# Sparse attention and two-expert routing in one launch: more of the attention loop written out, with the first quarter's routing spread over it

**Profile.** One profiled execution on the slowest core, in us unless ns is written; L12 is line 12 of the kernel. 1 busy time (PEld: TensorE's weight loads), 2 busy tenths in 40 slices (PEclk: granted clock), 3 DMA queues, 4 the chain that ended last, 5 costly groups with the idle time before them and its releaser, 6 DMA issues.

```text
span 815.0 us, 19484 instructions
## 1 busy us (share of the span) xinstructions
PE 677.8 (83%) x5770; PEld 618.4 (76%) x5773; DVE 550.0 (67%) x1880; ACT 418.0 (51%) x1056; POOL 422.8 (52%) x452
## 2 busy tenths in 40 slices
PE   2449999999988693371399999999999999999994
PEld 1438888888878563271299999999989999999994
DVE  8837566668876679652667676777777677676553
ACT  2626566556676442241455554555465565554551
POOL 2077777777765358777403443345434443434334
PEclk8559999999989975556599999999999999999998
DMA  9892455155221212539723234331433433212211
GB/s 293 271 246 71 115 146 141 51 136 144 85 86 35 91 66 76 166 133 296 262 79 111 68 119 137 105 110 60 147 104 110 125 126 114 66 59 78 67 59 49
DMA packets 90095, 97.82 MB, mean 120 GB/s; under 512 B 10028, under 2 KB 79030, under 8 KB 89901
## 3 DMA queue, kind: packets, MB, share of 16 engines
q1 hardware_dynamic: 71548, 62.39, 25.6%
q0 software_dynamic: 18480, 34.66, 13.6%
HBM read 81.85 MB, written 31.13 MB: 139 GB/s over the span
## 4 chain that ended last, share of the span: by engine, by line
PE 73%; DVE 6%; ACT 6%; issue 6%; POOL 4%; DMA 3%; SPq 1%; POOLq 0%; DVEq 0%; ACTq 0%
PE psE L1503 15%; PE psY L1294 9%; PE psE L1505 8%; PE psH L1493 8%; PE psH L1492 8%; PE psH L1494 7%; PE psQ L1283 4%; PE psQ L1304 4%; PE codes L1257 2%; PE psT L1266 2%; POOL expert_in L543 2%; PE psH L1476 2%; PE psL L1334 2%; ACT xT L1584 1%; DVE stats L674 1%
## 5 line engine op out<-in xcount | busy, mean ns | idle before, releaser
L514 POOL DMA_INDIRECT nbr<-xn_rows,idx x160 | 164.2, 1026 | 94.4 <-issue 80.2
L1503 PE MATMUL psE<-w_parts,h_hi 128*128 128x512 f32 x552 | 202.3, 400 | 0.0
L1746 ACT ACTIVATE z_all<-psH,b1T 128x384 f32<-128x384 f32 x192 | 112.2, 584 | 163.8 <-PE psH L1494 163.8
L1197 DVE TENSOR_TENSOR h_lo<-z_all,h_hi 128x384 fp32r<-128x384 f32 x192 | 106.6, 558 | 95.9 <-ACT h_hi L1747 91.5
L1505 PE MATMUL psE<-w_parts,h_lo 128*128 128x256 f32 x552 | 154.7, 280 | 0.0
L599 POOL DMA_INDIRECT out<-y_out,tok_now x72 | 74.3, 1032 | 112.0 <-DVE y_out L1173 96.0
L1492 PE MATMUL psH<-x_hi,w_hi 128*128 128x384 f32 (+2 forms) x384 | 125.5, 327 | 3.9 <-DVE x_lo L1152 2.2
L1493 PE MATMUL psH<-x_lo,w_hi 128*128 128x384 f32 (+2 forms) x384 | 126.1, 328 | 0.0
L1494 PE MATMUL psH<-x_hi,w_lo 128*128 128x384 f32 (+2 forms) x384 | 125.4, 327 | 0.0
L1503 PEld LDWEIGHTS psE<-w_parts,h_hi 128*128 128x128 f32 x552 | 103.8, 188 | 18.9
L1747 ACT ACTIVATE h_hi<-psH,b1T 128x384 fp32r<-128x384 f32 x192 | 111.1, 579 | 0.0
(11 more groups left out here) (351 smaller groups left out, 1117.1 us busy)
## 6 DMA issues: line engine op xcount, KB each, us to landing
w_raw<-in_L_ffn_W SPq DMA_DIRECT2D x16, 1024.0 KB, 5.9
x_in<-expert_in SPq DMA_DIRECT2D x25, 390.0 KB, 4.5
adj_even<-in_adj SPq DMA_DIRECT2D x4, 2048.0 KB
late<-in_adj SPq DMA_DIRECT2D x4, 2048.0 KB
expert_in<-pad_row SPq DMA_DIRECT2D x8, 520.0 KB, 5.8
x_all<-in_x SPq DMA_DIRECT2D x4, 1024.0 KB, 8.9
xn_rows<-z_all SPq DMA_DIRECT2D x4, 1024.0 KB
out<-x_all SPq DMA_DIRECT2D x4, 1024.0 KB, 5.4
```

The costliest lines, as they stand in the source:

```text
L514: pool.indirect_dma_start(nbr[:, u * K + k, :], None, xn_rows, bass.IndirectOffsetOnAxis(ap=idx[:, u, k:k + 1], axis=0), bounds_check=ROW0 ...
L1197: dve.tensor_tensor(h_lo[:, hc, :], h_f[:, hc, :], h_hi[:, hc, :].bitcast(F32), ALU.subtract).then_inc(hl_ready, 1)
L1503: pe.matmul(psE[:, q, :], h_hi[:, hc, m], w2_parts[:, b, hc].rearrange("p s c -> p (s c)"), start=(hc == 0), stop=False)
L1746: act.activation(h_f[:, hc, :], psH[:, hc % RING, 0:T], ACT.Relu, bias=b1T[:, e * HC + hc:e * HC + hc + 1])
```

**Old kernel.**

| what | before |
| --- | --- |
| median of 3 runs | 815.25 us (815.08 to 818.34) |
| time of the profiled execution | 816.69 us |
| its span in the trace | 815.0 us |
| mean granted clock of TensorE | 0.893 |
| PE busy | 677.8 us (83%) |
| DVE busy | 550.0 us (67%) |
| ACT busy | 418.0 us (51%) |
| POOL busy | 422.8 us (52%) |

**Computes.**

```python
def gnn(n, adj):                      # n: layernorm(x)
    scores = where(adj.T, (n @ Wq.T) @ (n @ Wk.T).T, -1e30)
    attn = where(adj.T, softmax(scores, axis=1), 0)
    return attn @ (n @ Wv.T)
x = x + gnn(layernorm(x), adj)
def ffn(n):                           # n: layernorm of the new x
    p = softmax(n @ W_router); topk_p, topk_i = top_k(p, 2); topk_p /= topk_p.sum(-1)
    return sum(combine[:, e] * (relu(n @ W1[e] + b1[e]) @ W2[e] + b2[e]) for e in range(8))
x = x + ffn(layernorm(x))
```

**Change tried.** Twenty tiles are written out in place of twelve. The sums of the first quarters begin eight tiles earlier, with pauses; the first quarter is normalised and turned at one tile of rows for each attention tile; its choice of experts moves from the tile before the last to tile 26, and its places from the last tile to tile 28. Seven of the second quarter's eight tiles of rows are normalised in the last seven attention tiles. Each quarter has its own home, so no quarter waits for another's scatter. The sync engine waits for the packed rows' two scatters to the experts alone, and not for their store to the output. The ranks of the third quarter go ahead of the packed query on TensorE.

```diff
-START = NT - 7
+PEEL = 5 * GT
+EARLY = NT - PEEL
+NORMS = EARLY + 5
+CHOOSE = NORMS + QT + 1
+SECOND = NT - QT + 1
+SUMS = tuple(EARLY + n for n in (0, 1, 2, 3, 6, 7, 8, 9, 14, 15, 16, 17))
...
-        pos = sb("pos", [P, 3, 2, QT], U32, sums)
+        pos = sb("pos", [P, 4, 2, QT], U32, sums)
...
-        home = (2, 0, 1, 0)
-        homes = (xg[:, 0], xg[:, 1], z_flat[:, 0:QT * CX].rearrange("p (u c) -> p u c", c=CX))
+        homes = tuple(z_flat[:, i * QT * CX:(i + 1) * QT * CX].rearrange("p (u c) -> p u c", c=CX) for i in range(2)) + (xg[:, 0], xg[:, 1])
 
         def rows_of(q):
-            return homes[home[q]]
+            return homes[q]
...
-        b2_rows = z_all[:].rearrange("p t c -> p (t c)")[:, HC * T:HC * T + E * C].rearrange("p (e c) -> p e c", c=C)
+        b2_rows = z_all[:].rearrange("p t c -> p (t c)")[:, NT * C - E * C:NT * C].rearrange("p (e c) -> p e c", c=C)
...
-            for b in range(3):
-                sp.wait_ge(scattered[b], 32 * QT * home.count(b))
-            sp.wait_ge(first_out, 48)
+            sp.wait_ge(scattered, 32 * QT * (NT // QT))
+            sp.wait_ge(first_in, 32)
...
-                b = home[q]
...
-            def scatter_packed(j, rows, done):
+                        pool.indirect_dma_start(expert_in, bass.IndirectOffsetOnAxis(ap=pos[:, q, c, u:u + 1], axis=0),
+                                                rows_of(q)[:, u, :], None, bounds_check=E * REGION - 1, oob_is_err=False).then_inc(scattered, 16)
+
+            def scatter_packed(j, rows, put, done):
                 i, at = which(j)
                 wait_alone(pool, placedp[i], at)
                 wait_alone(pool, xgp_ready[i], at)
                 for c in range(2):
                     pool.indirect_dma_start(expert_in, bass.IndirectOffsetOnAxis(ap=pos_p[:, c, :], axis=0),
-                                            rows[1], None, bounds_check=E * REGION - 1, oob_is_err=False).then_inc(done, 16)
+                                            rows[1], None, bounds_check=E * REGION - 1, oob_is_err=False).then_inc(put, 16)
                 pool.indirect_dma_start(out, bass.IndirectOffsetOnAxis(ap=tok_p[:, i:i + 1], axis=0),
                                         rows[0], None, bounds_check=N - 1, oob_is_err=False).then_inc(done, 16)
...
-            scatter_packed(0, first_rows, first_out)
+            scatter_packed(0, first_rows, first_in, first_out)
             pool.wait_ge(acc_clear, 1)
             pool.wait_ge(planned, 1)
-            pool.wait_ge(first_out, 48)
+            pool.wait_ge(first_out, 16)
...
-                if q == 3:
-                    dve.wait_ge(scattered[home[q]], 32 * QT)
                 dve.tensor_copy(rows[:, :, TOK].bitcast(I32), tok_i[:, w])
...
-            with dve.Fori(0, NG - 3) as g:
+            with dve.Fori(0, NG - PEEL // GT) as g:
                 for u in range(GT):
                     t = g * GT + u
                     search(t + 2, (u + 2) % GT)
@@ -1041,28 +1041,28 @@
                     score(t, u, g)
             dve.wait_ge(consts_step, 6)
             link(dve.tensor_copy(row_end[:, 1], iota_f[:, 1]))
-            shares(0, 0, 2 * QT)
-            for t in range(NT - 3 * GT, NT):
-                n = t - (NT - 3 * GT)
+            for t in range(EARLY, NT):
                 if t + 2 < NT:
                     search(t + 2, (t + 2) % GT)
                     name(t + 2, (t + 2) % GT)
-                if t + 1 == NT:
+                score(t, t % GT, t // GT)
+                if t in SUMS:
+                    n = SUMS.index(t)
+                    q, n = n // GT, n % GT
+                    if n == 0:
+                        shares(q, q * QT, q * QT + QT)
+                    sums_of(q * QT + n * 2, q % 2)
+                    if n == GT - 1 and q < 2:
+                        variance_of(q, q % 2)
+                for q in range(2):
+                    if t == SUMS[q * GT + GT - 1] + 1:
+                        spread_of(q, q % 2)
+                if t == CHOOSE - 2:
+                    first_flags()
+                if t == CHOOSE:
+                    choose_quarter(0)
+                if t == CHOOSE + 2:
                     place_quarter(0)
-                score(t, t % GT, t // GT)
-                if n == GT:
-                    spread_of(0, 0)
-                if n == 2 * GT:
-                    spread_of(1, 1)
-                    shares(1, 2 * QT, 3 * QT)
-                sums_of(n * 2, n * 2 // QT % 2)
-                if n == GT - 1:
-                    variance_of(0, 0)
-                    first_flags()
-                if n == 2 * GT - 1:
-                    variance_of(1, 1)
-                if t + 2 == NT:
-                    choose_quarter(0)
             dve.sem_inc(routep_step[1], ROUTEP)
             plan_rounds()
...
-            with pe.Fori(0, NG // 2 - 2) as i:
+            with pe.Fori(0, (EARLY - GT) // (2 * GT)) as i:
                 for u in range(2 * GT):
                     step(i * (2 * GT) + (GT + u), u % GT, 1 - u // GT, (i + u // GT, i + 1))
-            last_loop = NG // 2 - 2
-            for u in range(3 * GT):
-                t = NT - 3 * GT + u
-                step(t, u % GT, 1 - u // GT % 2, (last_loop + u // GT, last_loop + 1))
-                if START < t <= START + QT // 2:
-                    for n in range(2):
-                        logit_of(0, (t - START - 1) * 2 + n)
-                if START <= t < START + QT // 2:
-                    for n in range(2):
-                        rows_transposed(0, (t - START) * 2 + n)
-                if t + 1 == NT:
+            for u in range(PEEL):
+                t = EARLY + u
+                step(t, u % GT, 1 - u // GT % 2, (t // (2 * GT), (t + GT) // (2 * GT)))
+                if NORMS < t <= NORMS + QT:
+                    logit_of(0, t - NORMS - 1)
+                if NORMS <= t < NORMS + QT:
+                    rows_transposed(0, t - NORMS)
+                if t == CHOOSE + 1:
                     ranks_of(0)
             project(NT - 2, NT)
             weigh(NT - 1, GT - 1)
...
             logits(2)
+            ranks_of(2)
             query_packed(0)
-            ranks_of(2)
             logits(3)
...
-                    act.wait_ge(codes_ready, NT)
-                if q == 3:
-                    act.wait_ge(scattered[home[q]], 32 * QT)
+                    act.wait_ge(x2_ready, 2 * QT + 2)
+                if q == 1:
+                    norm_rows(q, b, QT - 1)
                 for u in range(QT + 2):
-                    if u < QT:
+                    if u < QT and q != 1:
                         norm_rows(q, b, u)
                     if u >= 2:
                         rows_turned(q, u - 2)
...
-            with act.Fori(0, NG - 4) as i:
+            with act.Fori(0, EARLY // GT - 1) as i:
                 for u in range(GT):
                     step(i * GT + (GT + u), u)
-            for t in range(NT - 3 * GT, NT):
-                if t == NT - 2 * GT:
-                    root(0, 0)
-                if t == NT - GT:
-                    root(1, 1)
-                if t == START:
+            for t in range(EARLY, NT):
+                for q in range(2):
+                    if t == SUMS[q * GT + GT - 1] + 1:
+                        root(q, q % 2)
+                if t == NORMS:
                     act.wait_ge(norm_ready, 1)
-                    act.wait_ge(x2_ready, QT + 2)
-                if START <= t < START + 2:
-                    for u in range(QT // 2):
-                        norm_rows(0, 0, (t - START) * (QT // 2) + u)
-                if START < t <= START + QT // 2:
-                    for u in range(2):
-                        rows_turned(0, (t - START - 1) * 2 + u)
-                if t == START + QT // 2 + 1:
+                if NORMS <= t < NORMS + QT:
+                    if t + 1 == NORMS + QT:
+                        act.wait_ge(x2_ready, QT + 2)
+                    norm_rows(0, 0, t - NORMS)
+                if NORMS < t <= NORMS + QT:
+                    rows_turned(0, t - NORMS - 1)
+                if t == CHOOSE:
                     scores_out(0)
+                if t >= SECOND:
+                    if t == SECOND:
+                        act.wait_ge(norm_ready, 2)
+                    norm_rows(1, 1, t - SECOND)
                 step(t, t % GT)
```

More of the change, by code:

```diff
@@ L335, in attention_and_experts @@
         ohp_ready = [sem("ohp_ready0"), sem("ohp_ready1")]; rankp_ps = [sem("rankp_ps0"), sem("rankp_ps1")]; placedp = [sem("placedp0"), sem("placedp1")]; routep_step = [sem("routep_step0"), sem("routep_step1")]
-        first_out = sem("first_out"); more_out = sem("more_out")
+        first_in = sem("first_in"); first_out = sem("first_out"); more_out = sem("more_out")
         route_consts = sem("route_consts"); consts_step = sem("consts_step"); rl_step = sem("rl_step")
@@ L344, in attention_and_experts @@
         rank_ps = sem("rank_ps"); placed = sem("placed"); mv_ready = sem("mv_ready")
```

(18 more changed lines are left out.)

**Effect.** Run time went down by 1.4%.

The changed kernel takes 805.73 us (median of 4 runs, 802.01 to 806.01); the kernel before took 816.10 us beside it (815.08 to 818.34). The ratio is 0.9859, with a 95% interval of 0.9822 to 0.9895: 1.4% faster. Its profiled execution took 806.01 us, with a span of 804.3 us (before 816.69 and 815.0).

The account below looks back on a forecast made before the run. Limits follow one another: mostly TensorE in attention tiles, VectorE's steps before the last score, then GpSimd. Attention ending about 5 us earlier and 1.3 us from the store give 815.25 - 5 - 1.3, about 809 us (803 to 815, 8 times in 10).

Parts of the forecast that it names:

- The last tile's score: Loop's end: choosing and placing the first quarter two to four tiles earlier removes about 5.9 us of wait before the last weighing.
- VectorE's load in tiles 26 to 29: Tiles 26 to 29: sums, search, choice and places on one VectorE give back an estimated 2 to 3 us of delay.
- Spreading: Attention loop: spreading the first quarter's bunched normalising, turning and logits, much of it TensorE's routing work, saves 1 to 3 us.
- The opposite case: Eight further written-out tiles lose 10 us, the end gains 6: about 818 us; slower by over 0.5% had chance 0.08.
- Early rows of the second quarter: Last attention tiles: normalising these rows early adds little, as the places hang on VectorE's planning after the loop.
- GpSimd sets the pace behind it: Behind the attention: GpSimd, nearly always busy from 304.68 to 393.50, sets the pace; all of the 5 us passes through.
- The packed store: Before the experts' first rows: the store, 0.97 us and 0.30 before it, leaves the path, 1.3 us more gain.

**Why the prediction came out as it did.**

The forecast was 809 us (803 to 815), faster; measured were 805.73. Sign and range held, and the gain of 10.4 us was larger than the 6.3 that were summed up. The main cause is that VectorE no longer chooses and places the first quarter ahead of the last attention tile's score, which is worth 6.0 us. The sum fell short as one cost was priced some 2 us too high and a gain of 1.9 us was missed, against a gain of about 1 us too much elsewhere; a part of the 10.4 us stays untraced. The steps in turn:

**The last tile's score (forecast 5.9 us): the main cause, its size by luck.** Before the change VectorE chose the first quarter's experts, waited 2.49 us for TensorE's ranks and placed them before it scored the last tile, and TensorE had nothing to weigh meanwhile. With both steps two to four tiles earlier, the time from the start of the last tile to VectorE's first instruction behind the attention's last copy fell from 17.62 to 11.58 us, 6.04 of the 10.7 us between the two profiles. With these two steps alone put back it was 18.55 us (the kernel took 808.30 us), while 11.58 stood in every other run that had them early. The make-up differs from the forecast, which counted all 5.9 us between the last two weighings. The wait itself gave 4.3 us, for 1.58 us, most of it projecting, lie between the two weighings anyway. The other 1.7 us came from the last weighing, which the forecast did not price: 4.12 us before, 2.38 now. Before, TensorE stood idle 4.31 us ahead of it, and its granted clock, still at 1.00 from 276 to 278 us, was 0.50 from 280 to 282. In all three traces with this idle time the last weighing took 4.12 to 4.62 us, in the four without it 2.38 at full clock.

**VectorE's load in tiles 26 to 29 (forecast 2 to 3 us back): too large, a mis-sized term.** The tile with the places takes 7.03 us, and 6.64 with choice and places moved back to the end: 0.4 us. The tile with the choice takes 7.00 us with it and 7.02 without. VectorE searches two tiles ahead, so a long tile can eat its lead instead of TensorE's time; that reading no run tests.

**Spreading (forecast 1 to 3 us): at the low end, and its ground was in part misread.** The forecast took 9.9 us of excess over five tiles of the kernel before for the first quarter's routing. 4.1 us of that were two dips of TensorE's granted clock: the first of the five tiles (8.31 us), which carries no such work but a square root, took 6.76 in a second profile of the same kernel, and the fourth (10.51 us) compares with 7.93 in the next. TensorE's routing work does only move: about 0.6 us in most of the tiles that now carry it. With the first quarter's rows bunched again the tiles took about 1.0 us longer, dips taken off. From before to after tiles 16 to 31 went from 105.3 to 104.49 us, dips taken off: 0.8 us, with the 0.4 us of the places already paid. With choice and places back at the end they took 104.09 us without a dip, so spreading by itself gave about 1.2. The opposite case, 818 us, had the further written-out tiles with two square roots among full tiles lose 10 us. The roots cost 0.1 us in one tile (6.76 us against 6.65 for a plain one) and 0.3 in the other (7.52 against 7.26), where no dip fell on them.

**Early rows of the second quarter (forecast: little): missed.** The forecast held that VectorE's planning after the loop hides this normalising, and that step failed. The rows are hidden, but not the table load behind them: ScalarE loads the square root's table only after its last copy of the second quarter's logits, and VectorE waits for that root. The load took 1.28 us in every trace; before, ScalarE started it 9.38 us after VectorE's restart, its first instruction behind the attention's last copy (284.78 to 294.16), now 6.84 us after it (275.81 to 282.65). It is over at 283.93, before VectorE has the variance ready, so that the wait fell from 2.13 to 0.28 us and the second quarter's scatter came 1.94 us earlier. With only these rows put back the wait was 3.46 us, and the stretch from that restart to the second quarter's first scatter took 21.02 instead of 17.96 us (19.90 before the change). The Trainium skill, "ScalarE: Activation LUTs", section "What ACT_TABLE_LOAD costs", puts the load at about 1283 ns for every set; the trace agrees with 1.28 us.

**GpSimd sets the pace behind it: right.** From the second quarter's scatter to the packed tile's it took 86.57 us before and 86.66 after, so that all that was won ahead of it passed through; the first quarter's scatter, 12.3 us earlier (276.50 to 264.20), gave nothing by itself, as GpSimd then stood idle 7.39 us. Nor did the fourth quarter's own home or the earlier ranks of the third quarter show a gain, since this stretch is as long as before.

**The packed store (forecast 1.3 us): mis-sized.** That the load of the experts' first rows no longer waits for this store was priced by its issue, 0.97 and 0.30 us. By landing it is 0.2 to 0.8 us, and 0.2 between the two profiles: the scatter ahead of it lands 2.75 to 3.42 us after its start, the store, issued 1.28 us later, 2.29 to 2.33, so both are in at nearly the same time. With the store waited for again the total did not move (805.05 us).

Together the terms (the last tile, tiles 16 to 31, the early rows, the store) make 6.0, 0.8, 1.9 and 0.2 to 0.6 us, 8.9 to 9.3, beside 10.4 us in the medians; the rest is not traced to the change. Between the two single profiles another 2.41 us lie ahead of tile 16, which are chance, and the dips took 0.3 us back in tiles 16 to 31 (three of them after, at 4.42 us, two before, at about 4.1). What stays open: whether the changed order also has fewer dips in these tiles. There were none to three in four runs with spread rows, and two and three in two of the kernel before, too few to tell.

**What to carry to other kernels.**

Work that one engine does ahead of its last step in a pipelined loop holds up the engines that wait for that step, as no later tile fills their time: here by 4.3 us, and by 1.7 us more as TensorE, idle until then, went on at a lower clock. The same work two to four tiles earlier cost 0.4 us. When an engine is freed early, look at what it does next in its own order: here that was a table load for which another engine waits. A transfer is taken off a path at the price of its landing behind its neighbour's, not of its issue.

**What the runs showed of the hardware.**

TensorE's granted clock falls inside a loop in which its one pause is a wait of 0.52 us a tile: a plain tile of 6.65 us has TensorE busy for 6.13, and the tile ahead of a dip looked like all the others. The dip shows as 4.00 of 4 us busy at a mean granted clock of 0.57, between stretches at 1.00 (2.4 GHz) where it was busy 3.48 to 4.00 of 4; from 240 to 244 us in the kernel before the clock was 0.50 (1.2 GHz) throughout. A dip made a tile 1.25 to 2.6 us longer and lay at other places in the two profiles of the same kernel. The seven profiles have two to four of them each in the attention, 3.2 to 7.5 us in all, a scatter of some 4 us beside a gain of 10.4, so single profiles have to be compared stretch by stretch.

GpSimd's scatters, 0.97 us each as a rule, are held up by some of VectorE's instructions. From the timelines of GpSimd and of VectorE in the changed kernel:

```profile
298.96 2.43 POOL L545 DMA_INDIRECT expert_in<-z_all,pos  x1 [0.30 <-issue]
...
306.80 4.42 POOL L545 DMA_INDIRECT expert_in<-z_all,pos  x1 [0.30 <-issue]
311.53 0.97 POOL L545 DMA_INDIRECT expert_in<-z_all,pos  x1 [0.30 <-issue]
```

```profile
298.25 2.29 DVE L764 TENSOR_TENSOR adj_even<-adj_even,code_u 128x4096 f16<-128x4096 uint16 x1
...
305.89 4.49 DVE L784 SCALAR_TENSOR_TENSOR adj_even<-adj_even,run 128x4096 f16<-128x4096 f16 x1
310.41 4.43 DVE L785 MAX8 top<-adj_even 128x8 f16<-128x4096 f16 x1
```

The two slow scatters, 2.43 and 4.42 us, run while VectorE combines two inputs of 4096 elements, and each ends 0.84 to 0.85 us behind that instruction; the scatter at 311.53, under the maximum search over one such input, takes 0.97 us. The same two stood in the kernel before. The Trainium skill, "GPSIMD Engine Reference", section "8. Key points", says that GpSimd shares its SBUF interfaces with VectorE and contends with instructions of two SBUF inputs; the trace agrees.
